# A decoder layer on eight cores: the last two context mixes put in other banks and another order, and four loads moved in the queue

### Which function is being tuned?

```python
# x: (16, 56, 256), ctx: (16, 1500, 256); 16 heads of 128, 8 groups of keys and values
x = x + attn(layernorm(x))                        # causal self-attention
# cross-attention, on ln_out = ln(layernorm(x))
core = gqa(q, k, v).reshape(b, s, nh * d)         # over the 56 rows themselves
kx, vx = split(einsum('bsi,oi->bso', ctx, w_kv_x))
kx = ln(kx)
xout = gqa(qx, kx, vx).reshape(b, s, nh * d)      # softmax over 1500 rows of context
catq = fp8(concatenate([core, xout]) / proj_smooth)
x = x + einsum('bsi,oi->bso', catq, wproj) * scale
# experts: top 4 of 16 by gate_w, all 16 computed
h = einsum('mh,eoh->emo', t, w1) + b1
act = a * sigmoid(1.702 * a) * (b + 1.0)
y = einsum('emi,edi->emd', act, w2) + b2
x = x + einsum('me,emd->md', G, y)
```

### What does the change do?

The last mix (chunks 12 and 13) accumulates in banks 4 and 5 in place of 0 and 1. Its first step waits for the first copy of the `UT` series in place of the fifth, and for the last reading of scores. The four steps of the fifth mix (chunks 10 and 11) get planned times of their own: the fourth moves from 14.27 to 14.14, between the second (14.11) and the third (14.16) block of transposes of chunk 13. In the queue, the loads of expert weights 2 and 3 move from 17.58 and 18.2 to 18.6 and 19.1, and the four small loads (bias rows, gate weights, gate bias, second bias) from 16.5 to 18.5. The loads of projection pieces 6 to 15 stay at 15.83 to 20.58, in steps of 0.53.

```diff
+C_MIX_TIMES = (1.77, 2.27, 2.77, 3.14)
...
-C_EXPERT_LOADS = (15.8, 16.07, 17.58, 18.2, 19.55, 20.75, 21.2, 20.6, 20.8)
-C_SMALL = 16.5
+C_EXPERT_LOADS = (15.8, 16.07, 18.6, 19.1, 19.55, 20.75, 21.2, 20.6, 20.8)
+C_SMALL = 18.5
...
     for n, group in enumerate(GROUPS):
-        steps += [(group[-1] + C_MIX[n] + C_MIX_PACE * step, "mix", (n, step)) for step in range(MIX_STEPS)]
+        pace = C_MIX_TIMES if n == len(GROUPS) - 2 else [C_MIX[n] + C_MIX_PACE * step for step in range(MIX_STEPS)]
+        steps += [(group[-1] + at, "mix", (n, step)) for step, at in enumerate(pace)]
...
-        mix_banks = [k.banks[:, j, :] for j in (0, 1)]
+        mix_banks, last_banks = ([k.banks[:, j, :] for j in pair] for pair in ((0, 1), (4, 5)))
+        LAST = len(GROUPS) - 1
...
         def mixed_at(n, kc):
-            return mix_banks[kc][:, 0:len(GROUPS[n]) * QR]
+            return (last_banks if n == LAST else mix_banks)[kc][:, 0:len(GROUPS[n]) * QR]
...
             def mix(n, step):
                 pe.wait_ge(PT_lo_done, 3 * GROUPS[n][-1] + (MIX_STEP * (step + 1) - 1) // 4 + 1)
                 if step == 0:
-                    wait(pe, UT_done, n)
+                    wait(pe, UT_done, n if n < LAST else 0)
                     if n == 0:
                         pe.wait_ge(weighted, 4)
+                    if n == LAST:
+                        pe.wait_ge(weighted, NCHUNK)
```

### Where does the old version spend its time?

The page is one execution under the profiler, slowest core; times in us unless marked ns, Lnnn a source line. Parts: engine busy times, 40 slices in busy tenths (PEclk is TensorE's granted clock), DMA queues, the critical chain, the costliest instruction groups (busy, mean ns, idle before and its releaser), DMA issues.

```text
span 385.8 us, 6066 instructions; the slowest of 8 cores (381.9 to 385.8 us)
## 1 busy us (share of the span) xinstructions
PE 366.7 (95%) x2118; PEld 304.2 (79%) x2118; DVE 232.1 (60%) x595; ACT 205.4 (53%) x418; POOL 121.8 (32%) x112
## 2 busy tenths in 40 slices
PE   4989999998999999999799999999999989999997
PEld 4656666786775676678689999997999979998995
DVE  3755756753586477694573455445543644677986
ACT  1444665553666866773877567447654684131110
POOL 2444748529254645574003012003020134300000
PEclk9999999999999999999999999999999999999999
DMA  6984540450356331023887523323616149999300
GB/s 120 295 269 135 206 144 1 119 206 2 91 128 191 109 107 57 2 80 92 176 192 195 143 80 121 80 80 66 144 50 227 56 129 318 325 308 330 128 1 12
DMA packets 21309, 53.18 MB, mean 138 GB/s; under 512 B 2848, under 2 KB 8096, under 8 KB 21152
## 3 DMA queue, kind: packets, MB, share of 16 engines
q1 hardware_dynamic: 20864, 52.28, 46.0%
q10 hardware_dynamic: 416, 0.52, 0.9%
HBM read 52.58 MB, written 0.21 MB: 137 GB/s over the span
## 4 chain that ended last, share of the span: by engine, by line
PE 76%; ACT 6%; DVE 6%; issue 5%; POOL 4%; DMA 3%; SPq 1%; DVEq 0%; ACTq 0%; POOLq 0%
PE banks L1440 16%; PE banks L208 12%; PE banks L1415 12%; PE banks L1670 7%; PE banks L1426 5%; PE banks L630 4%; PE banks L1679 4%; PE banks L968 4%; DMA w<-w_dram 3%; PE banks L665 2%; ACT c_P L1254 2%; PE banks L1451 1%; PE banks L659 1%; PE banks L1466 1%; PE banks L1467 1%
## 5 line engine op out<-in xcount | busy, mean ns | idle before, releaser
L1363 DVE TENSOR_TENSOR PT_lo<-banks,PT_hi 125x512 fp32r<-125x512 f32 x42 | 27.7, 685 | 36.1 <-ACT PT_hi L1267 35.9
L1440 PE MATMUL banks<-PT_hi,c_c_hi 125*128 125x256 f32 (+1 forms) x144 | 44.4, 308 | 0.9 <-ACT c_UT L1280 0.8
L1440 PE MATMUL banks<-PT_lo,c_c_hi 125*128 125x256 f32 (+1 forms) x144 | 43.3, 301 | 0.0
L1440 PE MATMUL banks<-PT_hi,c_c_lo 125*128 125x256 f32 (+1 forms) x144 | 43.3, 300 | 0.0
L1267 ACT ACTIVATE PT_hi<-banks 125x512 fp32r<-125x512 f32 x42 | 23.9, 595 | 36.3 <-PE banks L1426 36.3
L192 DVE TENSOR_REDUCE kss<-sq 125x4 f32<-125x512 f32 x48 | 32.3, 679 | 11.9 <-ACT sq L166 11.6
L166 ACT ACTIVATE sq<-banks 125x512 f32<-125x512 f32 x48 | 28.7, 600 | 20.0 <-PE banks L208 19.8
L1324 POOL TENSOR_TENSOR c_c_lo<-sq,c_c_hi 125x768 fp32r<-125x768 f32 x8 | 14.7, 1847 | 73.9 <-ACT c_c_hi L1300 73.9
L184 POOL TENSOR_TENSOR krs<-kss,mhalf 125x16 f32<-125x16 f32 x12 | 36.3, 3026 | 1.0
L1415 PE MATMUL banks<-cT_hi,q_hi 128*128 128x500 f32 x84 | 34.3, 408 | 0.0
L1415 PE MATMUL banks<-cT_hi,q_lo 128*128 128x500 f32 x84 | 32.9, 391 | 0.0
(11 more groups left out here) (273 smaller groups left out, 879.4 us busy)
## 6 DMA issues: line engine op xcount, KB each, us to landing
w<-w_dram SPq DMA_DIRECT2D x24, 512.0 KB, 3.9
w_in_q<-w_dram SPq DMA_DIRECT2D x7, 512.0 KB, 6.3
d_w<-w_dram SPq DMA_DIRECT2D x14, 256.0 KB, 13.6
stageT<-ctxT_dram SPq DMA_DIRECT2D x14, 250.0 KB, 6.2
d_w<-w_dram SPq DMA_DIRECT2D x6, 512.0 KB, 14.6
sq<-ctx_dram SPq DMA_DIRECT2D x8, 375.0 KB
stageT<-proj_w_dram SPq DMA_DIRECT2D x9, 256.0 KB, 6.1
spare<-attn_wo_dram SPq DMA_DIRECT2D x4, 512.0 KB, 5.1
```

Source lines behind the costliest of these rows:

```text
L1363: dve.tensor_tensor(k.PT_lo[0:TT_C, at[0], at[1], :], turned_at(i, r), k.PT_hi[0:TT_C, at[0], at[1], :].bitcast(F32), ALU.subtract).then_i ...
L1440: ins = pe.matmul(mixed_at(n, kc), c[:, j, kc * 128:(kc + 1) * 128], p[0:TT_C, slots(n), j, :], start=j == 0 and t == 0, stop=j == NT_C - ...
```

### How fast was the old version?

| what | value |
|---|---|
| median of 3 runs | 388.11 us |
| the profiled execution itself | 387.63 us |
| its span, core 1, the slowest of 8 (381.9 to 385.8) | 385.8 us |
| PE busy, share of the span | 366.7 us, 95% |
| mean granted TensorE clock, per core | 0.991 to 1.0 |
| DMA share, GB/s, 309.5 to 318.5 us | 0.52, 143 |
| DMA share, GB/s, 318.5 to 329.0 us | 1.00, 317 |
| DMA share, GB/s, 339.8 to 356.0 us | 1.01, 322 |
| PE on the chain that ended last | 76% |

### What did the forecast say?

TensorE was taken to bound the kernel where the change acts, with the last projection weights as a second path. Sum: 388.1 - 1.74 (two waits gone) + 0.2 (remaining wait) = 386.6 us, range 385.5 to 388.2.

### What happened to the run time?

The kernel now needs 1.2% more time.

The changed kernel took 392.78 us, median of 4 runs, beside 388.31 us for the kernel before: a ratio of 1.0123 (95% interval 1.0099 to 1.0147), so 4.8 us slower.

The account below looks back on a forecast made before the run.

Parts of the forecast that it names:

- two waits, 0.90 and 0.84 us: TensorE before the last transposes (VectorE freeing a bank) and at the last mix's first step (fifth mixture's copy): both go, 1.74 us.
- The last mix needs the later transposes only from its third step: Last transposes run about 1.3 us later, but the last mix needs them only two steps of some 2.2 us behind.
- The second path: Last projection weights: landing about 331.0, low part ready 333.23, used by TensorE from 334.16; slack 0.93 us, less than 1.74.
- The same bytes still go ahead of the last piece: Load queue before the last projection piece: same bytes through full DMA engines, so it lands 0.3 to 0.8 us earlier.
- A landing 2 us later: Small loads leave DMA engines idle 2 us; projection ends 1.1 us later, 389.2 us; slower by over 0.5% had chance 0.07.
- TensorE's wait, put at 0 to 0.5 us: TensorE's remaining wait on the last projection weights after the earlier landing: 0 to 0.5 us, entered as 0.2 in the sum.
- The rest moves as a block: After the projection: filler, layer norm and experts shift together; no expert matmul waited for a load.
- late expert weights are still early: In the load queue: two expert weights moved later still arrive early for their matmuls.

### Why was the prediction wrong?

The prediction was 386.6 us, 0.4% faster; the kernel took 392.8 us, 1.2% slower. The main cause is the order of the loads. The projection weights come in pieces 0 to 15 of 256 KB, and times below are counted from the issue of piece 7, which stands at the same place of TensorE's work in every kernel. The change puts four small loads and two expert weights, 1 MB, into the queue right ahead of pieces 12 and 13. Before, the expert weights had gone 4 to 5 us earlier, into gaps in which the queue waited for buffers. Piece 13 then landed at 20.6 us in the median of the cores, not 16.7. VectorE has to split it before it comes to the quantisation of the last output, and TensorE waited 0.9 to 4.9 us for that on all 8 cores. With the small loads and three expert weights behind the last piece, and all else as changed, the kernel took 0.9945 (0.9912 to 0.9978) of the time before.

Point by point, each step of the prediction in short:

- "TensorE loses two waits, 0.90 and 0.84 us, and gets to the projection 1.74 us earlier." The mechanism was right, on all cores; the term was too small. With the projection weights first in the queue, the projection ended at 22.2 us, against 24.4 before: 2.2 us. The rest is in the work behind each gap. Before, the four last transposes took 0.67 us on the chain and the first step of the last mix 2.39; without a gap they take 0.44 and 2.16. These 0.23 us each belong to the price of a wait. The second pair, before and with the projection weights first:

```profile
316.03 2.39 PE banks L1440 x18
```
```profile
310.44 2.16 PE banks L1445 x18
```

- "The last mix needs the later transposes only from its third step." True. But at their old place in the queue the small loads wait for these transposes as well, and the projection pieces behind them; with the mixes alone changed, piece 8 was issued 1 us later and the kernel was slower, 1.0065 (1.0040 to 1.0089).
- "The second path is the last piece, with 0.93 us of slack." This is the step that failed first. The slack was read at piece 15, the last one used. The path goes in other places: the copy of the last mixture stands behind the high part of piece 11 on ScalarE, and the last quantisation behind the low part of piece 13 on VectorE. The first had no slack before (on core 1 a high part that ended at 326.19, a mix that ended at 326.24). With the mixes alone changed TensorE waited there, 1.3 to 5.6 us. The second had 0.57 us on core 1, the slowest, and 0.15 to 1.54 over the 8 cores: the quantisation ended at 332.50 and the first matmul that reads it started at 333.07, by these two rows of the kernel before:

```profile
331.02 1.48 DVE L109 TENSOR_TENSOR xout<-c_yw,c_ym 128x336 fp32r<-128x336 bf16 x1
```
```profile
333.07 0.28 PE L1466 MATMUL banks<-PT_hi,xout 128*112 128x256 f32 x1
```

By an estimate from these numbers, a TensorE that comes 1.74 us earlier would have waited there even with piece 13 where it was.
- "The same bytes still go ahead of the last piece, through engines that are full, so it lands 0.3 to 0.8 us earlier." Wrong in sign and size: piece 15 landed 24.0 us after the issue of piece 7 in the median, against 21.3 before. The engines were not full all through: the queue had gaps while it waited for buffers, and the expert weights filled just these. In the 7 us that begin 6 us after the issue of piece 7 the DMA engines of core 4 were busy 0.93 of the time before (282 GB/s), and 0.45 of it in the changed kernel (122 GB/s). Moved behind piece 11, the expert weights leave the gaps unused and are still in the queue when piece 13 is issued. The loads ahead of piece 13 are the same in both kernels, so their bytes do not tell when it lands.
- "A landing 2 us later would end at 389.2 us", named as the way to a slower time, with a chance of 0.07. It had one of two halves, the small loads, at too small a price; with them behind the last piece the kernel still took 1.0062 of the time before, through the expert weights. TensorE's wait, put at 0 to 0.5 us and at 0.2 in the sum, was 0.9 to 4.9 us. The forecast also left out that the wait comes through piece 13 and that the clock falls behind it. On core 4 the last 12 projection matmuls took 2.87 us (333.47 to 336.34), against about 1.42 at 0.118 each, and the 12 filler matmuls 2.85 against 1.53: 2.8 us at 1.2 GHz on top of a wait of 4.8. Over the executions compared, 5.7 of the 8 cores had a mean granted clock under 0.993 in the changed kernel, 0.5 to 1.0 before, and 0.6 with the projection weights first. The Trainium skill, TensorE: Matmul & The Clock Gate, section HAM oscillation — how this bites in real kernels, states that waits for loads between matmuls bring the clock down and the work behind them starts cold; the trace agrees, by the 0.50 granted on core 4 from 333 to 339 us.
- "The rest moves as a block, and late expert weights are still early." True: no expert's matmuls waited for a load in the changed kernel, and with three of them still later one did so on two cores, for 0.4 us.

How the loss divides, by one profiled execution of each for the landings: with the small loads behind the last piece, piece 13 landed 2.6 us earlier (20.6 to 18.0) and the kernel took 1.0062 of the time before; with expert weights 2, 3 and 4 moved behind too, another 2.2 us (18.0 to 15.8) and 0.9945. With only the small loads put back where they were the kernel took 1.0075, with only the expert weights put back 1.0012. Each half of the change loses on its own, the loads 1.0108 (1.0022 to 1.0194) and the mixes 1.0065. The two do not simply add up: the wait of the mixes alone is for piece 11, which lands at 11.5 us in the changed kernel in place of 16.6, and no core of it shows that wait.

### What carries over to other kernels?

When a stage is fed by a ring of loads, moving its compute forward is worth only what the arrival of each load allows, and the one that binds is found by looking at what stands behind each load in every engine's fixed order, not at the last load alone. A load that is needed late is cheapest in the gaps that the queue leaves while it waits for buffers, or behind all the urgent ones; put between the two it leaves the gaps empty and delays the urgent ones. And a wait that reached TensorE here cost more than its length: the work right behind it took longer, and after most of the long ones the clock fell.

### What did the runs show of the hardware?

- A gap of 0.8 to 0.9 us in TensorE's stream cost 0.23 us more each in the work behind it (0.67 against 0.44 us for four transposes, 2.39 against 2.16 for 18 matmuls).
- Four small loads, 71 KB, took 2.1 us to issue, 0.4 to 0.6 us each, as long as a load of 512 KB (0.42). The large load issued behind them had the DMA engines full 2 us later on one core and some 4 us later on another, in the same execution (20 GB/s from 320 to 323 us on the latter). Why is open.
- In the changed kernel the clock of core 4 fell to 1.2 GHz 3.8 us into a wait of 4.8 us and came back 5.9 us after its end. It fell on core 5 too, where the waits in the projection were 1.0 and 0.3 us, and did not on core 2 of the kernel with two expert weights back at their old place in the queue, with one of 2.0 us.
